# A transformer chain on one core: normalising the softmax on GpSimd before the transposes, with the bias of V moved to the output of P·V

## The chip, the cores and the metric

One Trainium2 chip, one of its cores. The metric is the device time of one execution of the whole program in microseconds; the median of several runs is compared. The engines are called PE (TensorE: matrix products and transposes), DVE (VectorE), ACT (ScalarE), POOL (GpSimd) and SP (the queue that issues the transfers) in the profile.

## The reference

The program computes a chain of two layers on 1024 tokens of width 512 in float32. Layer 0 is a gated feed-forward (half weight), an attention with 32 heads of 128, and the same feed-forward again; layer 1 is a quantised feed-forward, a linear "retrieval" attention, and the quantised feed-forward again. What matters here is the attention of layer 0:

```python
q = hidden_states @ Wq + bq
k = hidden_states @ Wk + bk
v = hidden_states @ Wv + bv
q = rms_norm(q, gq)
k = rms_norm(k, gk)
...
attn = jnp.einsum('bhqd,bhkd->bhqk', q.astype(jnp.float32), k.astype(jnp.float32)) * scale
attn = jax.nn.softmax(attn, axis=-1)
out = jnp.einsum('bhqk,bhkd->bhqd', attn, v.astype(jnp.float32))
out = out.transpose(0, 2, 1, 3).reshape(B, S, INNER).astype(hidden_states.dtype)
return out @ Wo + bo
```

## The kernel before

The activation `x` stays on chip as 8 tiles of 128 tokens by 512. Each stage is a block in which the five engines run their own instruction streams, ordered by semaphores; a wait holds everything behind it on its engine. Every float32 product is made of three TensorE products of a high and a low part (`hi` a rounded copy, `lo` the rest: x - hi), so each operand costs a copy for `hi`, mostly on ScalarE, and a subtraction for `lo`, on VectorE or GpSimd.

**The qkv stage** (`qkv_block`) runs over 8 groups of four heads, and in each over Q, K and V. The sync queue loads a weight chunk of 1 MB, ScalarE makes `w_hi`, VectorE `w_lo`. TensorE makes 8 units of 128x512 into four PSUM banks; VectorE takes each out into `res`, adding the bias: for Q and K, which are stored transposed, a column of `core.cols` (a pointer scalar, L737), for V a row of `bv` spread over the partitions (L734). The sync queue writes `res` to scratch memory. At its start the queue issues the loads of Wq, `bo`, the four columns, Wk, `bv` (2 MB as spread) and Wv in this order. VectorE waits for all columns and for `bv` behind its first split and ahead of the second.

**The attention stage** (`attention_block`) has 256 steps, one for each head and each of its 8 query tiles of 128. The loop's body holds 16 steps, two heads; `l` is the step within it, `p` the step in all. The scores of a step are 128 queries by 1024 keys. Each engine works at several lags of one pipeline:

- TensorE in step p: scores(p); the 8 transposes of the probabilities of p - 2 (`T_LAG`), released by exp; the product with Wo of p - 12 (`WO_LAG`); a quarter of the product P·V of p - 6 (`PV_LAG`). P·V covers four steps together, 512 queries (`J` counts these), and its output, transposed, is `y`.
- VectorE in step p: in every fourth step, at `OUT_LAG` 10, the low part of y from PSUM (L1062); the maximum of scores(p) (L1066); the bias of exp (L1068); two low parts of the transposed probabilities of p - 2 (L1076); the reciprocal of the row sum (L1081); the update of a tile of x with the Wo product of p - 12, multiplied by that step's reciprocal (L1090). Then what the next head needs: in step 0 of a head `kn` (L1040: k times its gain and its RMS factor), in step 3 the high part of q (L1046), in step 4 its low part (L1051).
- ScalarE in step p: in every fourth step the high part of y from PSUM (L996); the high parts of the transposed probabilities (L1004); exp with the row sum as its second output (L1011); high parts of k (step 1), V (step 7) and Wo (step 5) for the next head.
- GpSimd: only low parts: k in step 1, V in step 7, Wo in step 5 of each head (L948).

So the softmax is normalised last, in the update of x: probabilities stay unnormalised through P·V and Wo. The bias of V is in V itself.

## Time and profile before

| what | value |
| --- | --- |
| median of 3 runs | 2360.88 us (2360.17 to 2362.53) |
| the profiled execution, its own time | 2360.17 us |
| its span in the trace | 2358.3 us |
| mean granted TensorE clock | 0.989 |
| PE busy | 2279.7 us (97%) |
| DVE busy | 1639.2 us (70%) |
| ACT busy | 1095.7 us (46%) |
| POOL busy | 754.8 us (32%) |

The span runs from the first to the last instruction. Busy shares are means over all stages: the page's row of 40 slices shows DVE at 9 tenths or more from the 13th slice to the 29th, where attention runs, and at 3 to 8 in the others. Attention's maxima start from 663.0 us to 1765.7 us.

### The profile page before, as it was taken

The page shows a single profiled execution, that of the slowest core. Times are in us where ns is not written, and L with a number is a line of the kernel's source. Part 1 is how long each engine was busy: PE and PEld are TensorE (multiplying, and loading weights), DVE is VectorE, ACT ScalarE, POOL GpSimd, SP SyncE. Part 2 cuts the span into 40 slices and gives each one's busy share as a digit, 9 for nine tenths or more (in the row PEclk, how much of TensorE's full clock was granted, in tenths as well). Part 3 has the DMA queues.
Part 4 walks back from the last instruction along what each step waited for, and adds up shares of the span by engine and source line. Part 5 has one row for each costly group of instructions (what it writes and reads, how often), then busy time and mean ns, then how long its engine had stood idle before and what let it go on. Part 6 is the DMA issues. An engine that isn't in the chain of part 4 may idle for free. (4 is left out here: it accounts for less than half of the span.)

```text
span 2358.3 us, 34122 instructions
## 1 busy us (share of the span) xinstructions
PE 2279.7 (97%) x11044; PEld 1867.9 (79%) x11044; DVE 1639.2 (70%) x2677; ACT 1095.7 (46%) x1782; POOL 754.8 (32%) x705
## 2 busy tenths in 40 slices
PE   7799999999979999999999999999998999899998
PEld 5678888888768888888888888888886788687887
DVE  5533333333379999999999999999986565784665
ACT  3222222222156666666666666666663343352442
POOL 5533322222321111112112111111113466572465
PEclk9999999999999999999999999999999999899999
DMA  2234434344221111111111111111101121131210
GB/s 98 100 136 147 142 136 147 130 146 147 103 85 64 44 50 62 53 40 62 53 40 62 59 34 62 62 40 54 63 23 41 40 77 43 33 124 39 72 58 37
DMA packets 91493, 177.42 MB, mean 75 GB/s; under 512 B 8096, under 2 KB 40864, under 8 KB 87968
## 3 DMA queue, kind: packets, MB, share of 16 engines
q1 hardware_dynamic: 91424, 176.54, 21.8%
q8 instruction: 39, 0.64, 0.1%
q14 instruction: 30, 0.25, 0.0%
HBM read 124.08 MB, written 52.43 MB: 75 GB/s over the span
## 5 line engine op out<-in xcount | busy, mean ns | idle before, releaser
L1004 ACT ACTIVATE at_pT_hi<-ps 128x512 fp32r<-128x512 f32 x512 | 278.3, 597 | 253.0 <-PE ps L1136 252.8
L348 PE MATMUL ps<-ln_xT_hi,ln_xT_lo 128*128 128x512 f32 x1488 | 382.0, 392 | 0.0
L1011 ACT ACTIVATE at_probs<-ps,at_nbias,rms 128x1024 f32<-128x1024 f32 x256 | 309.3, 1208 | 147.9 <-DVE at_nbias L1068 145.1
L348 PEld LDWEIGHTS ps<-ln_xT_hi,ln_xT_lo 128*128 128x128 f32 x1488 | 279.5, 188 | 62.8
L1076 DVE TENSOR_TENSOR at_pT_lo<-ps,at_pT_hi 128x512 fp32r<-128x512 f32 x512 | 326.9, 680 | 1.6 <-ACT at_pT_hi L1004 1.6
L1066 DVE TENSOR_REDUCE at_maxes<-ps 128x1 f32<-128x1024 f32 x256 | 311.4, 1216 | 17.6 <-PE ps L348 15.7
L773 POOL TENSOR_TENSOR qkv_acc<-qkv_acc,qkv_sq 128x512 f32<-128x512 f32 x128 | 165.3, 1292 | 342.7 <-ACT qkv_sq L682 341.4
L1136 PE MATMUL ps<-ident,at_probs 128*128 128x128 f32 x2048 | 265.3, 272 | 3.7 <-DVE at_pT_lo L1076 3.7
L1136 PEld LDWEIGHTS ps<-ident,at_probs 128*128 128x128 f32 x2048 | 238.1, 140 | 38.5 <-issue 5.3
L682 ACT ACTIVATE qkv_sq<-qkv_res 128x512 f32<-128x512 f32 x128 | 80.9, 632 | 372.1 <-DVE qkv_res L737 369.4
L348 PE MATMUL ps<-ln_xT_hi,qkv_w_hi 128*128 128x512 f32 x496 | 197.4, 398 | 12.7 <-DVE qkv_res L737 12.7
L1161 PE MATMUL ps<-at_pT_hi,at_v_hi 128*128 128x512 f32 x512 | 205.6, 402 | 2.5 <-DVE at_y_lo L1062 1.7
L1161 PE MATMUL ps<-at_pT_hi,at_v_lo 128*128 128x512 f32 x512 | 201.2, 393 | 0.0
L1161 PE MATMUL ps<-at_pT_lo,at_v_hi 128*128 128x512 f32 x512 | 199.1, 389 | 0.0
L1090 DVE SCALAR_TENSOR_TENSOR x<-ps,at_rsums,x 128x512 f32<-128x512 f32 x256 | 192.0, 750 | 9.9 <-PE ps L348 3.1
L348 PE MATMUL ps<-ln_xT_hi,qkv_w_lo 128*128 128x512 f32 x496 | 197.1, 397 | 0.0
L348 PE MATMUL ps<-ln_xT_lo,qkv_w_hi 128*128 128x512 f32 x496 | 197.1, 397 | 0.0
L948 POOL TENSOR_TENSOR at_o_lo<-at_o_raw,at_o_hi 128x512 fp32r<-128x512 f32 x32 | 41.1, 1286 | 456.4 <-ACT at_o_hi L1025 456.4
L948 POOL TENSOR_TENSOR at_v_lo<-at_v_raw,at_v_hi 128x1024 fp32r<-128x1024 f32 x32 | 76.8, 2401 | 236.5 <-ACT at_v_hi L986 236.5
L948 POOL TENSOR_TENSOR ln_xT_hi<-kn,ln_xT_hi 128x1024 fp32r<-128x1024 f32 x31 | 74.2, 2395 | 202.3 <-ACT ln_xT_hi L981 202.3
L348 PE MATMUL ps<-ln_xT_hi,first_hi 128*128 128x512 f32 x296 | 120.0, 405 | 7.4 <-DVE ln_xT_lo L229 4.0
L348 PE MATMUL ps<-at_o_hi,at_y_hi 128*128 128x512 f32 x256 | 121.7, 475 | 4.7 <-DVE x L1090 4.3
(250 smaller groups left out, 4655.1 us busy)
## 6 DMA issues: line engine op xcount, KB each, us to landing
scratch_q<-qkv_res SPq DMA_DIRECT2D x64, 256.0 KB, 2.0
scratch_k<-qkv_res SPq DMA_DIRECT2D x64, 256.0 KB, 2.0
scratch_v<-qkv_res SPq DMA_DIRECT2D x64, 256.0 KB, 2.3
k_raw<-scratch_k SPq DMA_DIRECT2D x32, 512.0 KB, 4.1
q_raw<-scratch_q SPq DMA_DIRECT2D x32, 512.0 KB, 5.1
at_v_raw<-scratch_v SPq DMA_DIRECT2D x32, 512.0 KB, 3.2
qkv_w<-in_Wq SPq DMA_DIRECT2D x8, 1024.0 KB, 4.9
qkv_w<-in_Wk SPq DMA_DIRECT2D x8, 1024.0 KB, 4.9
```

Of the source, the lines that this page charges most:

```text
L348: last = nc.tensor.matmul(out, s, m, start=(start and n == 0), stop=(stop and n == len(terms) - 1))
L682: nc.scalar.activation(sq[:, u % 2, :], res[u % 4][:], ACT.Square).then_inc(sq_done, 1)
L773: nc.gpsimd.tensor_tensor(part, part, sq[:, u % 2, :], ALU.add).then_inc(acc_done, 1)
L948: nc.gpsimd.tensor_tensor(dst, a, b, ALU.subtract).then_inc(done, 1)
L1004: nc.scalar.activation(pT2[jp][0][:, 4 * b:4 * b + 4, w * P:(w + 1) * P], T_BANKS[:, b * HALF:(b + 1) * HALF].rearrange("p (k n) -> p k n" ...
L1011: nc.scalar.activation(probs[l % 4][:], scores(l)[:], ACT.Exp, bias=nbias[:, l % 4:l % 4 + 1], scale=rq[:, l % NT:l % NT + 1], accum_out=s ...
L1066: nc.vector.reduce_max(maxes[:, l % 4:l % 4 + 1], scores(l)[:], AX.X).then_inc(s_max, 1)
L1076: nc.vector.tensor_tensor(pT2[jp][1][out], T_BANKS[:, b * HALF:(b + 1) * HALF].rearrange("p (k n) -> p k n", k=4), pT2[jp][0][out], ALU.su ...
L1090: nc.vector.scalar_tensor_tensor(out=x[:, tile, :], in0=core.bank(WO_BANK), scalar=rsums[:, c:c + 1], in1=x[:, tile, :], op0=ALU.mult, op1 ...
L1136: last = nc.tensor.transpose(T_BANKS[:, k * P:(k + 1) * P], probs[(l - T_LAG) % 4][:, k * P:(k + 1) * P], core.ident[:])
L1161: last = nc.tensor.matmul(core.bank(PV_BANK), a[:, k, :], b[:, k, :], start=(c == 0 and n == 0), stop=(c == 3 and n == len(terms) - 1))
```

## The change

The probabilities are normalised as soon as their sums are known: a new GpSimd pass per step multiplies the 128x1024 tile by the reciprocal, in place, and the transposes wait for it (`norm_done`) instead of for exp. The update of x becomes a plain addition. The bias of V is no longer added to V; since normalised probabilities sum to one, it is added to the output of P·V, as a column per head. For this VectorE takes that output into a new tile `y`, ScalarE makes its high part from there, later in its step, and GpSimd its low part, which VectorE made before. The PSUM bank of P·V is free when `y` is taken. The bias is loaded as a fifth column instead of a spread row.

```diff
--- before.py
+++ after.py
@@ -78,7 +78,7 @@
         self.k_raw, self.q_raw, self.kn = (ctx.enter_context(nc.sbuf_tensor(n, [P, TOK], F32))
                                            for n in ("k_raw", "q_raw", "kn"))
         self.cols = {n: ctx.enter_context(nc.sbuf_tensor(f"col_{n}", [P, HEADS], F32))
-                     for n in ("bq", "bk", "gq", "gk")}
+                     for n in ("bq", "bk", "bv", "gq", "gk")}
 
     def semaphore(self, name):
 
@@ -584,7 +584,6 @@
         acc = [sb(f"acc{t}", [P, TOK]) for t in (Q, K)]
         ones = sb("ones", [P, P])
         bo = sb("bo", [P, DM])
-        bv = sb("bv", [P, INNER])
         ms, sd, r0, corr, rs = (sb(n, [P, 2, NT]) for n in ("ms", "sd", "r0", "corr", "rs"))
         diag = sb("diag", [P, NT, P])
         w_in = [sem(f"w_in{t}") for t in range(3)]
@@ -594,7 +593,7 @@
         sq_done, acc_done, sums_done, ms_done, sd_done, rs_done, diag_done, spread_done, rms_done = (
             sem(n) for n in ("sq_done", "acc_done", "sums_done", "ms_done", "sd_done", "rs_done", "diag_done",
                              "spread_done", "rms_done"))
-        k_in, q_in, bo_in, bv_in = sem("k_in"), sem("q_in"), sem("bo_in"), sem("bv_in")
+        k_in, q_in, bo_in = sem("k_in"), sem("q_in"), sem("bo_in")
         kn_done, k0_hi_done = sem("kn_done"), sem("k0_hi_done")
 
         AT_SUMS, AT_SPREAD = 1, 3
@@ -626,7 +625,6 @@
             for n in core.cols:
                 sp.dma_start(core.cols[n][:], ins[n]).then_inc(core.cols_in, 16)
             load(0, K)
-            sp.dma_start(bv[:], ins["bv"].partition_broadcast(P)).then_inc(bv_in, 16)
 
             def body(g):
                 for t in (Q, K, V):
@@ -718,7 +716,6 @@
 
             split(0, Q)
             v.wait_ge(core.cols_in, 16 * len(core.cols))
-            v.wait_ge(bv_in, 16)
 
             def body(g):
                 for t in (Q, K, V):
@@ -731,8 +728,7 @@
 
                         wait(v, sq_done, g * 16 + max(min(t * UNITS + u - 3, 16), 0))
                         if t == V:
-                            nc.vector.tensor_tensor(res[u % 4][:], core.bank(u % 4), bv[:, bass.ds(g * HALF, HALF)],
-                                                    ALU.add).then_inc(res_done, 1)
+                            nc.vector.tensor_copy(res[u % 4][:], core.bank(u % 4)).then_inc(res_done, 1)
                         else:
                             nc.vector.tensor_scalar(res[u % 4][:], core.bank(u % 4),
                                                     bias[t][:, bass.ds(g * GROUP + u // 2, 1)], None, ALU.add)\
@@ -855,23 +851,23 @@
         o2 = pair("o", [P, DM])
         pT2 = pair("pT", [P, NT, HALF])
         y2 = pair("y", [P, HALF])
+        y = sb("y", [P, HALF])
         probs = [sb(f"probs{i}", [P, TOK]) for i in range(4)]
-        maxes, nbias, sums = (sb(n, [P, 4]) for n in ("maxes", "nbias", "sums"))
-        rsums = sb("rsums", [P, BODY])
+        maxes, nbias, sums, rsums = (sb(n, [P, 4]) for n in ("maxes", "nbias", "sums", "rsums"))
         k_in, q_in, v_in, o_in = (sem(f"{n}_in") for n in ("k", "q", "v", "o"))
         kn_done = sem("kn_done")
         k_hi, k_lo, q_hi, q_lo, v_hi, v_lo, o_hi, o_lo = (
             sem(f"{n}_done") for n in ("k_hi", "k_lo", "q_hi", "q_lo", "v_hi", "v_lo", "o_hi", "o_lo"))
-        s_scores, s_max, s_bias, s_exp, s_rsum = (
-            sem(n) for n in ("scores_done", "max_done", "bias_done", "exp_done", "rsum_done"))
+        s_scores, s_max, s_bias, s_exp, s_rsum, s_norm = (
+            sem(n) for n in ("scores_done", "max_done", "bias_done", "exp_done", "rsum_done", "norm_done"))
         s_T, s_pT_hi, s_pT_lo = sem("transposed"), sem("pT_hi_done"), sem("pT_lo_done")
-        s_pv, s_y_hi, s_y_lo = sem("pv_done"), sem("y_hi_done"), sem("y_lo_done")
+        s_pv, s_y, s_y_hi, s_y_lo = sem("pv_done"), sem("y_done"), sem("y_hi_done"), sem("y_lo_done")
         s_wo, s_added = sem("wo_done"), sem("added")
         prefetch = Prefetch(core, ctx, "at", following)
         ln = LayerNorm(core, ctx, "at", (2, 3), prefetch, ahead)
         block = core.open_block(ctx)
         rk, rq = core.rms[:, 0:TOK], core.rms[:, TOK:TOK + NT]
-        gq, gk = core.cols["gq"], core.cols["gk"]
+        gq, gk, bv = core.cols["gq"], core.cols["gk"], core.cols["bv"]
         T_BANKS, PV_BANK, WO_BANK = core.ps[2], 6, 7
 
         def scores(l):
@@ -954,6 +950,13 @@
                 part_lo(v2[hp][1][:], v_raw[:], v2[hp][0][:], v_lo, h + 1, v_hi)
 
             def step(i, l):
+                p = BODY * i + l
+                if exists(i, l):
+
+                    pool.wait_ge(s_rsum, p + 1)
+                    nc.gpsimd.tensor_tensor(probs[l % 4][:], probs[l % 4][:],
+                                            rsums[:, l % 4:l % 4 + 1].broadcast_to([P, TOK]), ALU.mult)\
+                        .then_inc(s_norm, 1)
                 h, hp, there = next_head(i, l)
                 if l % NT == 1 and there:
                     k_part(h, hp)
@@ -964,6 +967,9 @@
                 if l % NT == 5 and exists(i, l):
                     hh, par = 2 * i + l // NT, l // NT
                     part_lo(o2[par][1][:], o_raw[:], o2[par][0][:], o_lo, hh + 1, o_hi)
+                if l % 4 == OUT_LAG % 4 and exists(i, l, OUT_LAG):
+                    J, jp, _, _ = lagging(i, l, OUT_LAG)
+                    part_lo(y2[jp][1][:], y[:], y2[jp][0][:], s_y_lo, J + 1, s_y_hi)
                 if last_heads(i) and l == 12:
                     prefetch.low(pool, nc.gpsimd)
                 if final(i, l) is not None:
@@ -989,11 +995,6 @@
 
             def step(i, l):
                 p = BODY * i + l
-                if l % 4 == OUT_LAG % 4 and exists(i, l, OUT_LAG):
-                    J, jp, _, _ = lagging(i, l, OUT_LAG)
-                    act.wait_ge(s_pv, J + 1)
-                    wait(act, s_wo, 4 * (J - 1))
-                    nc.scalar.activation(y2[jp][0][:], core.bank(PV_BANK), ACT.Copy).then_inc(s_y_hi, 1)
                 if exists(i, l, T_LAG):
                     q = p - T_LAG
                     J, jp, _, w = lagging(i, l, T_LAG)
@@ -1011,6 +1012,11 @@
                     nc.scalar.activation(probs[l % 4][:], scores(l)[:], ACT.Exp, bias=nbias[:, l % 4:l % 4 + 1],
                                          scale=rq[:, l % NT:l % NT + 1], accum_out=sums[:, l % 4:l % 4 + 1])\
                         .then_inc(s_exp, 1)
+                if l % 4 == OUT_LAG % 4 and exists(i, l, OUT_LAG):
+                    J, jp, _, _ = lagging(i, l, OUT_LAG)
+                    act.wait_ge(s_y, J + 1)
+                    wait(act, s_wo, 4 * (J - 1))
+                    nc.scalar.activation(y2[jp][0][:], y[:], ACT.Copy).then_inc(s_y_hi, 1)
                 h, hp, there = next_head(i, l)
                 if l % NT == 1 and there:
                     k_split(h, hp)
@@ -1057,10 +1063,12 @@
             def step(i, l):
                 p = BODY * i + l
                 if l % 4 == OUT_LAG % 4 and exists(i, l, OUT_LAG):
-                    J, jp, _, _ = lagging(i, l, OUT_LAG)
-                    v.wait_ge(s_y_hi, J + 1)
-                    nc.vector.tensor_tensor(y2[jp][1][:], core.bank(PV_BANK), y2[jp][0][:], ALU.subtract)\
-                        .then_inc(s_y_lo, 1)
+                    J, _, _, _ = lagging(i, l, OUT_LAG)
+                    head = 2 * i + (l - OUT_LAG) // NT
+                    v.wait_ge(s_pv, J + 1)
+                    wait(v, s_y_lo, J)
+                    nc.vector.tensor_scalar(y[:], core.bank(PV_BANK), bv[:, bass.ds(head, 1)], None, ALU.add)\
+                        .then_inc(s_y, 1)
                 if exists(i, l):
                     v.wait_ge(s_scores, p + 1)
                     nc.vector.reduce_max(maxes[:, l % 4:l % 4 + 1], scores(l)[:], AX.X).then_inc(s_max, 1)
@@ -1078,17 +1086,15 @@
                             pT2[jp][0][out], ALU.subtract).then_inc(s_pT_lo, 1)
                 if exists(i, l):
                     v.wait_ge(s_exp, p + 1)
-                    nc.vector.reciprocal(rsums[:, l:l + 1], sums[:, l % 4:l % 4 + 1]).then_inc(s_rsum, 1)
+                    nc.vector.reciprocal(rsums[:, l % 4:l % 4 + 1], sums[:, l % 4:l % 4 + 1]).then_inc(s_rsum, 1)
                 if exists(i, l, WO_LAG):
                     _, jp, _, w = lagging(i, l, WO_LAG)
-                    tile, c = jp * 4 + w, (l - WO_LAG) % BODY
+                    tile = jp * 4 + w
                     if final(i, l) is not None:
                         ln.vector_first(v, final(i, l))
                     v.wait_ge(s_wo, p - WO_LAG + 1)
-                    v.wait_ge(s_rsum, p - WO_LAG + 1)
                     wait(v, s_added, p - WO_LAG)
-                    nc.vector.scalar_tensor_tensor(out=x[:, tile, :], in0=core.bank(WO_BANK), scalar=rsums[:, c:c + 1],
-                                                   in1=x[:, tile, :], op0=ALU.mult, op1=ALU.add)\
+                    nc.vector.tensor_tensor(x[:, tile, :], core.bank(WO_BANK), x[:, tile, :], ALU.add)\
                         .then_inc(s_added, 1)
                     if final(i, l) is not None:
                         v.wait_ge(s_added, STEPS - NT + final(i, l) + 1)
@@ -1129,7 +1135,7 @@
                     last.then_inc(s_scores, 1)
                 if exists(i, l, T_LAG):
                     q = p - T_LAG
-                    pe.wait_ge(s_exp, q + 1)
+                    pe.wait_ge(s_norm, q + 1)
                     for b in range(2):
                         wait(pe, s_pT_lo, 2 * (q - 1) + b + 1)
                         for k in range(4 * b, 4 * b + 4):
@@ -1150,7 +1156,7 @@
                     J, jp, hp, c = lagging(i, l, PV_LAG)
                     if c == 0:
                         pe.wait_ge(s_pT_lo, 8 * J + 8)
-                        wait(pe, s_y_lo, J)
+                        wait(pe, s_y, J)
                         if jp == 0:
                             pe.wait_ge(v_lo, 2 * i + (l - PV_LAG) // NT + 1)
                     terms = []
@@ -1735,7 +1741,7 @@
         "Wq": chunks(a["L0_attn_Wq"]), "Wk": chunks(a["L0_attn_Wk"]), "Wv": chunks(a["L0_attn_Wv"]),
         "Wq_first": c(blocks(a["L0_attn_Wq"])[:, :, :CHUNK // KB]),
         "Wo": c(a["L0_attn_Wo"].reshape(HEADS, HD, DM)), "bo": c(a["L0_attn_bo"]),
-        "bq": cols(a["L0_attn_bq"]), "bk": cols(a["L0_attn_bk"]), "bv": c(a["L0_attn_bv"]),
+        "bq": cols(a["L0_attn_bq"]), "bk": cols(a["L0_attn_bk"]), "bv": cols(a["L0_attn_bv"]),
         "gq": cols(a["L0_attn_gq"]), "gk": cols(a["L0_attn_gk"]),
         "wgu": paired(padded(a["L1_ffn_w_gate"]), padded(a["L1_ffn_w_up"])),
         "wdT": padded(a["L1_ffn_w_down"].T).reshape(IB, P, DM),
```

## Rows read from the trace of the kernel before

**Rows 1.** Table by stretches: steady attention; busy us of each engine, granted clock, DMA share, GB/s
```profile
700.00:1740.00 1040.00, 1039.05 (x5488) 866.06 (x5488) 951.82 (x1581) 664.82 (x1102) 180.84 (x90) 1.00 0.16 53
```

**Rows 2.** Timeline of TensorE in attention: start us, us, engine, line, operation
```profile
1206.52 1.54 PE L348 MATMUL ps<-ln_xT_hi,ln_xT_lo 128*128 128x512 f32 x6
...
1210.85 1.54 PE L348 MATMUL ps<-ln_xT_hi,ln_xT_lo 128*128 128x512 f32 x6
```

**Rows 3.** Timeline of VectorE in attention, in brackets its idle time and the releaser
```profile
1228.95 0.16 DVE L1081 RECIPROCAL at_rsums<-at_sums 128x1 f32<-128x1 f32 x1 [0.17 <-ACT at_probs L1011]
1229.14 0.75 DVE L1090 SCALAR_TENSOR_TENSOR x<-ps,at_rsums,x 128x512 f32<-128x512 f32 x1
...
1251.21 1.28 DVE L1040 SCALAR_TENSOR_TENSOR kn<-k_raw,col_gk,rms 128x1024 f32<-128x1024 f32 x1
1252.40 1.22 DVE L1066 TENSOR_REDUCE at_maxes<-ps 128x1 f32<-128x1024 f32 x1
...
1255.23 0.16 DVE L1081 RECIPROCAL at_rsums<-at_sums 128x1 f32<-128x1 f32 x1 [0.17 <-ACT at_probs L1011]
...
1277.21 0.17 DVE L1081 RECIPROCAL at_rsums<-at_sums 128x1 f32<-128x1 f32 x1 [0.17 <-ACT at_probs L1011]
1277.32 0.75 DVE L1090 SCALAR_TENSOR_TENSOR x<-ps,at_rsums,x 128x512 f32<-128x512 f32 x1
1277.99 1.21 DVE L1066 TENSOR_REDUCE at_maxes<-ps 128x1 f32<-128x1024 f32 x1
```

**Rows 4.** Groups of instructions: busy us, mean ns of one, idle before and its releasers
```profile
L1066 DVE TENSOR_REDUCE at_maxes<-ps 128x1 f32<-128x1024 f32 x256 | 311.4, 1216 | 17.6 <-PE ps L348 15.7
...
L1090 DVE SCALAR_TENSOR_TENSOR x<-ps,at_rsums,x 128x512 f32<-128x512 f32 x256 | 192.0, 750 | 9.9 <-PE ps L348 3.1 <-DVE at_rsums L1081 0.7
...
L948 POOL TENSOR_TENSOR ln_xT_hi<-kn,ln_xT_hi 128x1024 fp32r<-128x1024 f32 x31 | 74.2, 2395 | 202.3 <-ACT ln_xT_hi L981 202.3
...
L1062 DVE TENSOR_TENSOR at_y_lo<-ps,at_y_hi 128x512 fp32r<-128x512 f32 x64 | 44.3, 692 | 21.7 <-ACT at_y_hi L996 18.9
```

**Rows 5.** Timeline of all engines at the start of the qkv stage
```profile
110.29 1.91 ACT L665 ACTIVATE qkv_w_hi<-qkv_w 128x2048 fp32r<-128x2048 f32 x1 [3.22 <-DMA qkv_w<-in_Wk]
115.20 2.75 DVE L694 TENSOR_TENSOR qkv_w_lo<-qkv_w,qkv_w_hi 128x2048 fp32r<-128x2048 f32 x1 [5.40 <-DMA qkv_bv<-in_bv]
...
118.76 0.76 PE L348 MATMUL ps<-ln_xT_hi,qkv_w_hi 128*128 128x512 f32 x1 [12.65 <-DVE qkv_res L737]
```

**Rows 6.** Timeline of VectorE and GpSimd in the retrieval stage and in ffn1
```profile
2066.40 1.29 POOL L1522 TENSOR_TENSOR rt_wo<-rt_wo 128x512 f32<-128x512 f32 x1
2066.47 1.77 DVE L1594 TENSOR_TENSOR rt_sig<-rt_sig,rt_r 128x512 f32<-128x512 f32 x1
...
2067.65 2.01 POOL L1510 TENSOR_TENSOR rt_w_lo<-first_raw,rt_w_hi 128x642 fp32r<-128x642 f32 x1
...
2205.31 1.22 DVE L1350 TENSOR_TENSOR first_lo<-first_raw,first_hi 128x1024 fp32r<-128x1024 f32 x1
...
2205.47 2.21 POOL L1222 TENSOR_TENSOR f1b_nearest<-f1b_nearest,f1b_over 128x512 f32<-128x512 f32 x1 [5.38 <-DVE f1b_over L1215]
```

**Rows 7.** Four lines of VectorE by themselves: duration ns min/median/max, first and last start
```profile
L1068 DVE TENSOR_SCALAR at_nbias<-at_maxes,rms x256: 212/214/218, 664.3 to 1766.9; 128x1 f32<-128x1 f32 x128
...
L1046 DVE TENSOR_SCALAR ln_xT_lo<-q_raw,col_gq x32: 733/744/754, 657.9 to 1717.6; 128x1024 fp32r<-128x1024 f32 x32
...
L1212 DVE TENSOR_SCALAR f1b_nearest<-f1b_magnitude x30: 414/419/1378, 2204.2 to 2352.0; 128x512 f32<-128x512 f32 x30
...
L1215 DVE TENSOR_TENSOR f1a_over<-f1a_nearest,f1a_magnitude x30: 691/692/1941, 1889.3 to 2041.3; 128x512 f32<-128x512 f32 x30
```

**Rows 8.** Timeline at the start of attention
```profile
665.95 1.27 DVE L1040 SCALAR_TENSOR_TENSOR kn<-k_raw,col_gk,rms 128x1024 f32<-128x1024 f32 x1
...
667.38 1.03 PE L1136 MATMUL ps<-ident,at_probs 128*128 128x128 f32 x8
```

**Rows 9.** Timeline of TensorE at the end of attention
```profile
1787.34 0.47 PE L348 MATMUL ps<-at_o_hi,at_y_hi 128*128 128x512 f32 x1 [2.47 <-DVE x L1090]
```

## The prediction

> **What bounds the kernel now.** I began with the page's busy shares: TensorE is busy 97% of the span, VectorE 70%, ScalarE 46%, GpSimd 32%. These are means over stages, so I next took the table by stretches. In the steady part of the attention stage [rows 1] the reader is to see two numbers: TensorE 1039 of 1040 us, but VectorE 952 of 1040, and GpSimd only 181. Attention sets the pace by TensorE, with VectorE right behind it. The timeline gives the pace of a step (one query tile of one head): the scores products begin 4.33 us apart [rows 2], 34.6 us for a head of 8 steps.
>
> The timeline of VectorE gives the other side [rows 3]. From the maximum of a step to its reciprocal it takes 2.83 us (1252.40 to 1255.23), then 0.11 to the update of x and 0.67 more to the next maximum: 3.61 us. In the first half of the loop's body the gap behind the reciprocal is 0.19 instead (1228.95 to 1229.14). To this come three long operations per head: `kn` and the low part of q, 1.28 each, and the high part of q, 0.74. The groups of instructions show what VectorE had to spare [rows 4]: 17.6 us of idle time ahead of 256 maxima, 0.55 us per head; and 18.9 us in which it waited for ScalarE's high part of y, 0.59 per head.
>
> **What the change costs and gives, part by part.**
>
> *bv in the qkv stage.* The second `w_lo` split (K's) waited 5.40 us and started at 115.20, put down to the bv transfer; its other input was ready at 112.20 (110.29 + 1.91) [rows 5]. The first result, behind it on VectorE, released TensorE at 118.76. Without the 2 MB transfer the split can start at 112.3; the fifth column load puts the next issues of the sync queue some 0.5 later, and Wk may land that much later. I take -2.7 us (bounds 0, if Wk becomes the late one, and -3.0, the whole distance from 112.20). The eviction of V without the add stays one VectorE pass from PSUM, in a stage in which VectorE waits for TensorE.
>
> *VectorE's own saving in attention.* The update of x loses its pointer scalar: 751 to the 692 of a plain tensor_tensor of that size (0.750 and 0.692 in [rows 4]), 8 x 0.06 = 0.48 per head. The new `y` costs 0.75 where `y_lo` cost 0.69: +0.12 per head for two. It waits for TensorE alone, so the 0.59 go. Slack per head: 0.55 + 0.48 + 0.59 - 0.12 = 1.50 us. TensorE's 4.33 us per step don't change, so the saving gives no time; it is only room.
>
> *The new GpSimd work.* The normalisation is a two-input pass over 128x1024. The low part of k is the same size and form and takes 2.395 us [rows 4]; I take 2.40, since the broadcast operand is still read (bounds 1.3, as for half the elements in [rows 6], should it count as one input, and 3.1, the point named below). Per head 8 x 2.40 + k and v 4.8 + o 1.29 + two `y_lo` 2.58 = 27.9 us of 34.6. It fits. Its latency too: exp ends before the reciprocal, the pass ends 2.64 us after the reciprocal (0.16 reciprocal, 0.08 hand-over, 2.40), some 5.5 us after the step's maximum began, and the transposes come two steps, 8.66 us, after the scores. So a plain step hides it, even with one more 2.4 us GpSimd operation ahead. ScalarE's `y_hi` only moves behind exp, on an engine with 36% idle in [rows 1].
>
> *What the longer GpSimd work does to VectorE.* Here is the cost. GpSimd and some VectorE operations exclude each other [rows 6]: `rt_sig` (two SBUF inputs) starts at 2066.47, 0.07 after a GpSimd pass that ends at 2067.69, and ends at 2068.24, 0.55 after it, taking 1.77 instead of 0.69. The GpSimd pass dispatched at 2067.65 then ends late in its turn. The other way round, a pass dispatched at 2205.47 ends 1.15 after VectorE's operation (2206.53). So an operation is held whole until the other ends, and then runs some 0.14 short of its full time. The tensor_scalar from SBUF to SBUF is held too: 419 ns as a median, up to 1378; the two-input one 692, up to 1941 [rows 7]. Not held are the tiny ones: the bias of exp keeps 212 to 218 ns in all 256, though GpSimd was active in a sixth of that stage [rows 1, 7]. The maxima and PSUM evictions have one SBUF operand at most. What is left per head is `kn`, q high (744 for 1024 elements, the fast form) and q low. Before, GpSimd's passes lay elsewhere and none was held (1.28 each, [rows 3]). Now each of the three stands right behind the x update, 0.72 us after a reciprocal whose own normalisation starts 0.24 after it and holds until 2.64: a plain collision costs 2.64 - 0.72 - 0.14 = 1.8 us.
>
> Walk one head in a regime where VectorE is late, from the end of `kn` (0), all by the durations above. GpSimd: the held normalisation ends 2.25, the next is released at 2.99 and ends 5.4, k low 7.75, normalisation 10.1, `y_lo` 11.36; the normalisation of step 3 is dispatched at 11.32. VectorE: maximum -0.08, reciprocals 2.75, 6.97 (with `y`), 10.52, and q high asks at 11.24. So it comes 0.08 us ahead of the pass: held 0.12, net nothing. In the first half of the body each step has 0.08 more behind the reciprocal, it asks at 11.48, and loses: held until the pass ends, net 2.0. Then, in either case: q low meets the idle GpSimd's normalisation of step 4 in the plain way, net 1.8; `kn` meets v low, which ends 0.6 after it asks, net 0.5. Sum per head: 2.3 if q high wins, 4.3 if it loses. Less the slack of 1.50: +0.8 or +2.8 us per head. Two steps of lead don't absorb it: it recurs every head, and the transposes need the low parts of the step before, so TensorE can be ahead of VectorE by about 2.1 us once, not per head. Heads alternate between the halves of the body, so I take the mean, 1.8, times 31 preparations of a next head: +56 us (bounds +25 and +87).
>
> A page's rule bears on this race. The Trainium skill, GPSIMD Engine Reference, section Performance versus the Vector engine, has 4497 ns for a tensor_tensor of 2048 fp32, so an estimate of 2.25 for 1024. By it GpSimd's chain of passes would end before q high asks in each head, and the time would be that of "q high always loses" below; the trace's 2.395 for this size differs, and I go by it. The skill, SBUF — State Buffer, section Who interferes with whom, calls this an exclusive lock for two-input and 2-port operations, in which issue order decides who blocks; the held operations above agree.
>
> *Ends of attention.* At the start VectorE's first `kn` runs 665.95 to 667.22 and the first transposes began at 667.38 [rows 8]; the first normalisation now runs behind it to 669.5: +2.1 (bounds 0, 4.8 for two passes). At the end TensorE waited 2.47 us for an x update that stood behind `y_lo` on VectorE [rows 9]; `y` comes earlier there, but y's low part takes a longer way (0.75 + 0.6 + 1.29 against 0.6 + 0.69). I take -1 (bounds -2, +1.4).
>
> **Sum.** Against the profiled execution's 2360.2 us (0.7 below the median of the runs): -2.7 + 56 + 2.1 - 1 = +54.4, so 2415 us.
>
> **Rivals.**
> - *q high always wins*: 2360.2 + 25 - 1.6 = 2384. For it: 0.08 us decides, and one wait less per step may close the gap behind the reciprocal.
> - *q high always loses*: 2360.2 + 87 - 1.6 = 2446. For it: any GpSimd pass some 0.1 us quicker, or a slower VectorE step.
> - *Not slower*: the held time stays within the slack. This has one place, q low at 1.8 net and `kn` at 0.5, and the point is 1.50 net per head. If the normalisation took 1.3 instead of 2.4 the plain collision would be 2.64 - 1.1 - 0.72 - 0.14 = 0.7, and with 0.5 for `kn` and nothing for q high the total 1.2: TensorE stays the bound and the time is 2360.2 - 2.7 + 2.1 - 1 = 2358.6. Against it: nothing shows a two-input pass of GpSimd at that rate.
> - *Gain at the start only*: no hold at all, and TensorE's slow spell in the qkv stage also goes; some 5 us, 2355. Little speaks for it.
> - *GpSimd becomes the bound*: its 27.9 us and the 3.3 us in which it is held itself reach the 36.4 us of the slower head when a pass takes 3.1 (8 x 0.7 more). At 3.0 the three collisions have already grown by 0.6 each: 1.8 + 1.8 = 3.6 per head, 2360.2 + 31 x 3.6 - 1.6 = 2470, and upward from there.
>
> **Chances.** Mixture 0.42; always wins 0.20; always loses 0.18; not slower 0.12; GpSimd bound 0.05; gain 0.03. The range 2375 to 2465 holds the first three, 0.80, with some 10 to 20 us for the errors of their terms. A measurement tells 0.2% (4.7 us) from no change: slower 0.85, within 0.2% 0.12 (the 2358.6 case lies in it), faster 0.03.
>
> **What would show it.** `kn`, q high and q low at means of about 1.8, 1.8 and 3.1 us where they were 1.28, 0.74 and 1.28, with ends just behind GpSimd's; the normalisation at about 2.4 with some longer records; VectorE's idle time ahead of the maxima near zero; TensorE idle in attention, some 1.8 us per head; K's split in the qkv stage at 112.3 to 112.7. Wrong would be: those three at their old lengths, GpSimd busy without gaps (then it is the bound), or TensorE waiting for the normalisation at every step.

## The result and the profile after

The changed kernel takes 2423.7 us (median of 4 runs, 2422.68 to 2427.15) against 2360.76 (4 runs of the kernel before on the same chip, 2360.17 to 2362.53): ratio 1.0267, 95% interval 1.0253 to 1.0282, or +63 us. The profiled execution took 2423.64, against the 2360.17 of the one before.

The page has PE 2308.4 us (95%), DVE 1737.5 (72%), ACT 1094.3 (45%), POOL 1318.2 (54%). The stretch of [rows 1], after:

```profile
700.00:1740.00 1040.00, 1002.62 (x5152) 812.08 (x5153) 979.48 (x1484) 625.20 (x1039) 662.31 (x366) 1.00 0.15 50
```

The granted clock is full in both. TensorE's busy time falls by 3.5%, but the count of its products falls from 5488 to 5152, by 6.1%: go by the count, as modelled ends of pipelined products count part of a wait as busy. The lines by themselves place it. Attention's maxima are L1066 before, L1074 after; `kn`, q high and q low are L1046, L1052 and L1057:

```profile
L1074 DVE TENSOR_REDUCE at_maxes<-ps x256: 1203/1212/1225, 663.1 to 1832.9; 128x1 f32<-128x1024 f32 x128
...
L1046 DVE SCALAR_TENSOR_TENSOR kn<-k_raw,col_gk,rms x31: 1268/2484/2701, 666.0 to 1769.3; 128x1024 f32<-128x1024 f32 x31
...
L1052 DVE TENSOR_SCALAR ln_xT_lo<-q_raw,col_gq x32: 753/1912/2000, 657.9 to 1783.1; 128x1024 fp32r<-128x1024 f32 x32
...
L1057 DVE SCALAR_TENSOR_TENSOR ln_xT_lo<-q_raw,col_gq,ln_xT_lo x32: 1267/2486/2548, 658.7 to 1788.5; 128x1024 fp32r<-128x1024 f32 x32
...
L957 POOL TENSOR_TENSOR at_probs<-at_probs,at_rsums x256: 1883/1894/2880, 666.2 to 1836.0; 128x1024 f32<-128x1024 f32 x128
```

From the start of the first maximum to that of the last it is 1169.8 us instead of 1102.7: +67.1, beside +64.7 of the whole span. So attention holds all of the loss. Three operations of each head, and only these, last 1.2 us longer at the median, and the new pass takes 1.89 us. The timelines of the two engines show one head (start us, us; in brackets the idle time):

```profile
1286.36 2.66 DVE L1046 SCALAR_TENSOR_TENSOR kn<-k_raw,col_gk,rms 128x1024 f32<-128x1024 f32 x1
...
1299.45 0.16 DVE L1089 RECIPROCAL at_rsums<-at_sums 128x1 f32<-128x1 f32 x1 [0.17 <-ACT at_probs L1012]
1299.53 0.69 DVE L1097 TENSOR_TENSOR x<-ps,x 128x512 f32<-128x512 f32 x1
1300.14 2.00 DVE L1052 TENSOR_SCALAR ln_xT_lo<-q_raw,col_gq 128x1024 fp32r<-128x1024 f32 x1
...
1305.57 2.53 DVE L1057 SCALAR_TENSOR_TENSOR ln_xT_lo<-q_raw,col_gq,ln_xT_lo 128x1024 fp32r<-128x1024 f32 x1
```

```profile
1283.67 2.42 POOL L944 TENSOR_TENSOR at_v_lo<-at_v_raw,at_v_hi 128x1024 fp32r<-128x1024 f32 x1
1286.03 1.91 POOL L957 TENSOR_TENSOR at_probs<-at_probs,at_rsums 128x1024 f32<-128x1024 f32 x1
...
1299.69 1.89 POOL L957 TENSOR_TENSOR at_probs<-at_probs,at_rsums 128x1024 f32<-128x1024 f32 x1 [0.31 <-DVE at_rsums L1089]
1305.12 1.89 POOL L957 TENSOR_TENSOR at_probs<-at_probs,at_rsums 128x1024 f32<-128x1024 f32 x1 [3.54 <-DVE at_rsums L1089]
```

Each of the three asks while a pass runs and ends a fixed time behind it: `kn` at 1289.02, 1.08 us after 1287.94; q high at 1302.14, 0.56 after 1301.58; q low at 1308.10, 1.09 after 1307.01. TensorE's waits are in its groups:

```profile
L1142 PE MATMUL ps<-ident,at_probs 128*128 128x128 f32 x2048 | 273.1, 275 | 25.6 <-DVE at_pT_lo L1084 20.6 <-POOL at_probs L957 4.8
...
L348 PE MATMUL ps<-at_o_hi,at_y_hi 128*128 128x512 f32 x256 | 124.0, 485 | 23.5 <-DVE x L1097 23.2
```

It waits for VectorE's next low parts and for its next x update, what stands behind a held operation, and little for the pass itself (4.8 us).

### The profile page after: what moved, and what is told of

Read it like the earlier page. It is cut to its first block and busy times, and to the rows that moved or that the text cites. A ratio compares the mean times of both kernels' runs of the same rounds, so it can differ in the third digit from the quotient of the medians.

```text
span 2423.0 us, 34736 instructions
## 1 busy us (share of the span) xinstructions
PE 2308.4 (95%) x11044; PEld 1867.0 (77%) x11044; DVE 1737.5 (72%) x2677; ACT 1094.3 (45%) x1782; POOL 1318.2 (54%) x1025
## 5 line engine op out<-in xcount | busy, mean ns | idle before, releaser
L957 POOL TENSOR_TENSOR at_probs<-at_probs,at_rsums 128x1024 f32<-128x1024 f32 x256 | 488.6, 1909 | 429.4 <-DVE at_rsums L1089 429.4
L1074 DVE TENSOR_REDUCE at_maxes<-ps 128x1 f32<-128x1024 f32 x256 | 310.8, 1214 | 20.0 <-PE ps L348 19.9
L1142 PE MATMUL ps<-ident,at_probs 128*128 128x128 f32 x2048 | 273.1, 275 | 25.6 <-DVE at_pT_lo L1084 20.6
L1097 DVE TENSOR_TENSOR x<-ps,x 128x512 f32<-128x512 f32 x256 | 176.9, 691 | 3.9 <-PE ps L348 3.1
L348 PE MATMUL ps<-at_o_hi,at_y_hi 128*128 128x512 f32 x256 | 124.0, 485 | 23.5 <-DVE x L1097 23.2
L733 DVE TENSOR_SCALAR qkv_res<-ps,col_bq 128x512 f32<-128x512 f32 x64 | 47.8, 750 | 110.6 <-PE ps L348 109.3
L1167 PEld LDWEIGHTS ps<-at_pT_hi,at_v_hi 128*128 128x128 f32 x512 | 96.1, 188 | 29.7 <-issue 6.4
```

What stands on the lines that cost most here:

```text
L348: last = nc.tensor.matmul(out, s, m, start=(start and n == 0), stop=(stop and n == len(terms) - 1))
L733: nc.vector.tensor_scalar(res[u % 4][:], core.bank(u % 4), bias[t][:, bass.ds(g * GROUP + u // 2, 1)], None, ALU.add)\
L957: nc.gpsimd.tensor_tensor(probs[l % 4][:], probs[l % 4][:], rsums[:, l % 4:l % 4 + 1].broadcast_to([P, TOK]), ALU.mult)\
L1074: nc.vector.reduce_max(maxes[:, l % 4:l % 4 + 1], scores(l)[:], AX.X).then_inc(s_max, 1)
L1097: nc.vector.tensor_tensor(x[:, tile, :], core.bank(WO_BANK), x[:, tile, :], ALU.add)\
L1142: last = nc.tensor.transpose(T_BANKS[:, k * P:(k + 1) * P], probs[(l - T_LAG) % 4][:, k * P:(k + 1) * P], core.ident[:])
```

## The experiments

"Stretch" is that time from the first to the last maximum, in the profiled execution; 31.9 heads lie in it (255 steps by 8). Four of the kernels compute something else, as their expectations say: off_path, write_only and full_pass leave out the scaling by the reciprocal, and bias_only adds the bias of V to unnormalised values. The medians of the kernel before on the chips used were 2363.67 (for off_path, write_only, wait3 and wait2), 2361.51 (for wait1, bias_only, norm_only and full_pass) and 2363.31 (for y_tile, bv_late and best).

| kernel | median us | ratio to before, 95% | stretch us |
| --- | --- | --- | --- |
| before | | 1 | 1102.7 |
| after | 2423.7 | 1.0267 [1.0253, 1.0282] | 1169.8 |
| off_path | 2425.12 | 1.0262 [1.0242, 1.0283] | 1171.3 |
| write_only | 2353.12 | 0.9959 [0.9944, 0.9974] | 1097.4 |
| wait3 | 2349.42 | 0.9940 [0.9923, 0.9957] | 1093.9 |
| wait2 | 2363.10 | 1.0001 [0.9992, 1.0011] | 1108.7 |
| wait1 | 2397.62 | 1.0148 [1.0131, 1.0165] | 1141.7 |
| bias_only | 2347.50 | 0.9945 [0.9928, 0.9961] | 1092.0 |
| norm_only | 2455.52 | 1.0396 [1.0379, 1.0414] | 1196.8 |
| full_pass | 2458.94 | 1.0413 [1.0392, 1.0434] | 1203.2 |
| y_tile | 2352.15 | 0.9960 [0.9947, 0.9974] | 1093.5 |
| bv_late | 2358.40 | 0.9981 [0.9972, 0.9990] | 1100.8 |
| best | 2346.02 | 0.9934 [0.9921, 0.9948] | 1093.5 |

**off_path: does the pass cost by its latency?** The rival to "held operations" was that the transposes now wait for a longer chain.

```diff
+wait(pool, s_norm, p)
-nc.gpsimd.tensor_tensor(probs[l % 4][:], probs[l % 4][:],
+nc.gpsimd.tensor_tensor(spare, probs[l % 4][:],
                         rsums[:, l % 4:l % 4 + 1].broadcast_to([P, TOK]), ALU.mult)
...
+wait(act, s_norm, p - 3)
...
-pe.wait_ge(s_norm, q + 1)
+pe.wait_ge(s_exp, q + 1)
```

> The changed kernel with the same GpSimd pass per step, reading the same tiles, but writing into a spare tile, and with the transposes released by exp as before. The probabilities stay unnormalised: the scaling by the reciprocal is left out of the output. Exclusion theory (VectorE's k and q operations are held by the pass, 3.5 us net per head against 1.5 us of slack): the pass still holds them, so the time stays at 2418 to 2426 us, with kn near 2.4 us, q high near 1.9 and q low near 2.4. Latency theory (the loss comes from transposes that wait for the pass): the time falls back to 2355 to 2363 us.

It stays at 2425: the transposes no longer wait for the pass, and it costs the same. Only exp still waits for it, for the pass of four steps earlier, which has to have read the tile that exp overwrites; in the trace that comes to 3.0 us in all. `kn`, q high and q low are held as in the changed kernel (medians 2427, 1911, 2485 ns). Latency is out.

**write_only: is it what GpSimd does with its inputs?** The pass is replaced by a product of one column and two fills; the transposes are released by exp, and the two added waits are those of off_path.

```diff
-nc.gpsimd.tensor_tensor(probs[l % 4][:], probs[l % 4][:],
-                        rsums[:, l % 4:l % 4 + 1].broadcast_to([P, TOK]), ALU.mult)
+nc.gpsimd.tensor_tensor(spare3[:], probs[l % 4][:, 0:1], rsums[:, l % 4:l % 4 + 1], ALU.mult)
+nc.gpsimd.memset(spare, 1.0)
+nc.gpsimd.memset(spare2[:], 1.0)
...
-pe.wait_ge(s_norm, q + 1)
+pe.wait_ge(s_exp, q + 1)
```

> As the kernel before this one in the list, but the GpSimd pass is replaced by one tiny product of one column and two fills (128x1024 and 128x512), 0.2 + 0.95 + 0.5 = 1.6 us that write and read nothing. The scaling is left out of the output. If the exclusion covers any GpSimd work, kn, q high and q low are each held to about 1.84 - 0.72 = 1.1 us and the head loses 3 x 1.0 - 1.5 = 1.5 us, some 2405 us. If it is the reading that excludes a two-input operation, kn and q low keep 1.28 us, only q high (the fast form, with both ports) may be held, about 1.0 us, which is under the slack: 2355 to 2361 us. The latency theory also gives 2355 to 2361, but no held operation at all.

The three lines by themselves:

```profile
L1052 DVE SCALAR_TENSOR_TENSOR kn<-k_raw,col_gk,rms x31: 1265/1276/1500, 663.2 to 1696.3; 128x1024 f32<-128x1024 f32 x31
...
L1058 DVE TENSOR_SCALAR ln_xT_lo<-q_raw,col_gq x32: 753/1561/1643, 655.1 to 1709.3; 128x1024 fp32r<-128x1024 f32 x32
L1063 DVE SCALAR_TENSOR_TENSOR ln_xT_lo<-q_raw,col_gq,ln_xT_lo x32: 1267/1276/1283, 655.9 to 1714.4; 128x1024 fp32r<-128x1024 f32 x32
```

And the groups of the two fills:

```profile
L962 POOL MEMSET ln_xn<- 128x1024 f32 x256 | 244.5, 955 | 0.0
...
L963 POOL MEMSET at_spare<- 128x512 f32 x256 | 134.7, 526 | 0.0
```

The two operations with two SBUF inputs are free beside fills; the fast tensor_scalar with one is still held, 1.56 us for 0.74. So there are two kinds of collision here: two-input operations collide with a GpSimd pass that reads, the fast form with a fill too. The Trainium skill, SBUF — State Buffer, section Who interferes with whom, says both: a VectorE instruction with two SBUF inputs contends with a GpSimd one that reads SBUF and not with one that only writes, and the 2-port modes contend with GpSimd at all. These rows agree, if the tensor_scalar of 0.74 us is in such a mode, as its speed suggests.

**wait3, wait2, wait1: take the collisions away one by one.** GpSimd's pass of the step waits until VectorE has done the operation that it would hold. The three waits stand ahead of the passes of steps 0, 3 and 4 of a head; wait2 has the first two, wait1 the first alone.

```diff
 pool.wait_ge(s_rsum, p + 1)
+nh, _, more = next_head(i, l)
+if l % NT == 0 and more:
+    pool.wait_ge(kn_done, nh)
+if l % NT == 3 and more:
+    pool.wait_ge(q_hi, nh + 1)
+if l % NT == 4 and more:
+    pool.wait_ge(q_lo, nh + 1)
```

> The changed kernel, whole computation; GpSimd's pass of the steps 0, 3 and 4 of a head first waits until VectorE's kn, q high and q low of that step are done, so that it comes later by 0.7 to 1.3 us and can't hold them. Exclusion theory: the three return to 1.28, 0.74 and 1.28 us, TensorE is the bound again and the time is 2355 to 2362 us. Latency theory: the normalised probabilities come still later, so the time stays at 2420 us or rises.

> As wait3, but only for kn and q high; q low still collides (held 1.15 us net per head). If the slack of VectorE is 1.5 us per head, one collision is hidden and the time is that of wait3 within 5 us. If the holds counted in full without slack, it would be 31 x 1.15 = 36 us above wait3.

> As wait3, but only kn is protected; q high and q low collide (2.3 us net per head). One held operation cost 14 us over wait3, three cost 74. If the loss is the sum of the holds less a fixed slack near 0.7 us per head, two give 31 x (2.3 - 0.7) = 50 us over wait3, 35 over before; if the steps share the slack unevenly, anything between 30 and 50 over wait3. The latency theory says no difference to wait3.

wait3 has all of the change, all 256 passes included, and is 74 us faster than it, and faster than the kernel before. Its stretch of [rows 1]:

```profile
700.00:1740.00 1040.00, 1039.65 (x5537) 877.50 (x5536) 949.60 (x1596) 677.32 (x1117) 711.17 (x392) 1.00 0.16 53
```

And the group of its maxima:

```profile
L1081 DVE TENSOR_REDUCE at_maxes<-ps 128x1 f32<-128x1024 f32 x256 | 312.5, 1221 | 44.7 <-PE ps L348 43.7
```

GpSimd is busier than in the changed kernel (711 us for 662), TensorE back at 1039.65, with 5537 products where [rows 1] has 5488. This settles the cause: the cost is the three held operations. The steps between the four kernels give a price for each hold:

| held per head | kernel | idle ahead of maxima | PE waits for x | PE waits for pT_lo | stretch | step per head |
| --- | --- | --- | --- | --- | --- | --- |
| none | wait3 | 44.7 | 2.4 | 0 | 1093.9 | |
| q low, 1.14 | wait2 | 25.9 | 8.3 | 1.5 | 1108.7 | 0.46 |
| and q high, 1.14 | wait1 | 25.8 | 12.2 | 19.1 | 1141.7 | 1.04 |
| and `kn`, 1.22 | after | 20.0 | 23.2 | 20.6 | 1169.8 | 0.88 |

(The held time is the mean of the line less its mean when free, in us: 2.41 - 1.28, 1.88 - 0.74, 2.49 - 1.28.) Even the first hold costs 0.46 us of its 1.14, though VectorE had 1.4 us of idle time per head (44.7 us over 32 heads). That idle time is not where it is needed. Summed by step over the steady heads of wait3, it lies ahead of the maxima of the steps 0 (0.67 us per head), 3 (0.20) and 7 (0.34), with 0.03 at step 4 and none elsewhere. q low stands at the end of step 4: the two results behind its hold are what TensorE wants next, and with it held (wait2) the idle time at step 7 is gone and that at step 0 is 0.38, so it absorbs 0.6 us and no more.

**bias_only and norm_only: the two halves of the change.** bias_only is the change without the pass, with the old update of x by the reciprocal; norm_only is the kernel before with the pass and the plain update.

```diff
 # bias_only, against the change
-pool.wait_ge(s_rsum, p + 1)
-nc.gpsimd.tensor_tensor(probs[l % 4][:], probs[l % 4][:],
-                        rsums[:, l % 4:l % 4 + 1].broadcast_to([P, TOK]), ALU.mult).then_inc(s_norm, 1)
...
 # norm_only, against the kernel before
+pool.wait_ge(s_rsum, p + 1)
+nc.gpsimd.tensor_tensor(probs[l % 4][:], probs[l % 4][:],
+                        rsums[:, l % 4:l % 4 + 1].broadcast_to([P, TOK]), ALU.mult).then_inc(s_norm, 1)
...
```

> The change without its normalisation: no GpSimd pass, transposes released by exp, x updated with the reciprocal as before; the bias moved, y taken out by VectorE, its low part on GpSimd, bv as a column. The bias then meets unnormalised probabilities, so its scaling is left out. Exclusion theory: nothing is held, the time is that of wait3, 0.6% below the kernel before (-10 to -16 us): some 4 us from the start of the qkv stage, some 9 from TensorE's waits of about 0.22 us at each new P.V product, which the early take-out of y removes. If these waits were nothing, only the 4 us would be seen.

> The kernel before with the normalisation alone: GpSimd pass, transposes behind it, plain update of x; bias of V, y's parts and the bv load stay as before. Exclusion theory: three operations held as in the changed kernel (3.4 us net per head), but VectorE also keeps its wait for ScalarE at y_lo (0.59 per head): worse than the changed kernel by 31 x 0.5 = 15 us and the 4 us of the qkv stage, +75 to +90 us over before. If the loss came from the new way of y instead, it would be within 10 us of before.

bias_only is 14 us faster than before, norm_only 94 us slower; together +80, not +63. The 17 us between are an interaction: where y is still taken out in two readings, every delay of VectorE reaches TensorE by one way more. In norm_only the P·V products wait 14.9 us for `at_y_lo`; in the kernel before it was 1.7:

```profile
L1164 PE MATMUL ps<-at_pT_hi,at_v_hi 128*128 128x512 f32 x512 | 207.4, 405 | 15.0 <-DVE at_y_lo L1067 14.9
```

Of the -14, some 3 to 4 us are the bv load, and the rest shows in two timelines of TensorE, first the kernel before, where a new P·V product follows a Wo product:

```profile
1221.98 0.39 PE L348 MATMUL ps<-at_o_lo,at_y_hi 128*128 128x512 f32 x1
1222.21 0.40 PE L348 MATMUL ps<-at_o_hi,at_y_lo 128*128 128x512 f32 x1
1222.66 0.47 PE L1161 MATMUL ps<-at_pT_hi,at_v_hi 128*128 128x512 f32 x1
1222.97 0.39 PE L1161 MATMUL ps<-at_pT_lo,at_v_hi 128*128 128x512 f32 x1
```

and then bias_only:

```profile
1202.16 0.39 PE L348 MATMUL ps<-at_o_hi,at_y_lo 128*128 128x512 f32 x1
1202.39 0.39 PE L1164 MATMUL ps<-at_pT_hi,at_v_hi 128*128 128x512 f32 x1
```

Products start 0.23 us apart; before, the first of a new P·V came 0.45 behind the last Wo product, though no idle time is written beside it, and the next 0.31 behind that. TensorE there waits for VectorE's second reading of the bank (`at_y_lo`, 1221.82 to 1222.51). Two P·V products begin in each head. If all 64 were delayed by 0.30 us, it would be 19 us; the stretch shows 10.7. The starts in the two traces settle it. What the two spacings have above 0.23 us each comes to 9.2 us over the 64 places in the kernel before, and to nothing in bias_only. Of these 9.2 us, 8.8 lie at the second P·V product of a head, 0.17 and 0.30 us by turns in the steady heads; the first loses 0.01 to 0.03. So one place per head waits, not two. The same sum is 28.3 us in norm_only and 1.8 in the changed kernel. So the holds add 19 us at these places where y is taken out in two readings and 2 where it is taken in one: that is the interaction of 17 us, and the reason why norm_only's 94 exceed the 75 to 90 expected.

**full_pass: does the length of the pass matter?** The second operand is a tile of ones instead of the broadcast column, so this kernel doesn't normalise.

```diff
-nc.gpsimd.tensor_tensor(probs[l % 4][:], probs[l % 4][:],
-                        rsums[:, l % 4:l % 4 + 1].broadcast_to([P, TOK]), ALU.mult)
+nc.gpsimd.tensor_tensor(probs[l % 4][:], probs[l % 4][:], spare, ALU.mult)
...
+nc.gpsimd.memset(spare, 1.0).then_inc(s_ones, 1)
```

> The changed kernel whose GpSimd pass multiplies by a tile of ones of full width instead of by the broadcast reciprocal: the same work, two full operands, so 2.40 us instead of 1.89; the division by the row sum is left out. This is the pass that the prediction assumed. Each collision then costs 1.65 net instead of 1.15. If all three stay, 31 x 1.5 = 46 us more than the changed kernel (+105 to +115 over before); if q high wins its race in half or all of the heads, as the prediction's walk has it, +50 to +85.

```profile
L959 POOL TENSOR_TENSOR at_probs<-at_probs,ln_xn 128x1024 f32<-128x1024 f32 x256 | 638.2, 2493 | 310.5 <-DVE at_rsums L1092 310.5
...
L1060 DVE SCALAR_TENSOR_TENSOR ln_xT_lo<-q_raw,col_gq,ln_xT_lo 128x1024 fp32r<-128x1024 f32 x32 | 92.5, 2890 | 0.0
...
L1055 DVE TENSOR_SCALAR ln_xT_lo<-q_raw,col_gq 128x1024 fp32r<-128x1024 f32 x32 | 80.5, 2515 | 2.9 <-PEq L569 2.9
...
L1049 DVE SCALAR_TENSOR_TENSOR kn<-k_raw,col_gk,rms 128x1024 f32<-128x1024 f32 x31 | 60.3, 1945 | 0.0
```

And one head's race of q high in its timelines:

```profile
1320.20 2.40 POOL L959 TENSOR_TENSOR at_probs<-at_probs,ln_xn 128x1024 f32<-128x1024 f32 x1
...
1320.45 2.70 DVE L1055 TENSOR_SCALAR ln_xT_lo<-q_raw,col_gq 128x1024 fp32r<-128x1024 f32 x1
```

The full operand makes the pass 2.39 us (a plain one in its timeline; the mean has those that VectorE holds) where the broadcast one takes 1.89. Held time rises from 3.50 to 0.67 + 1.77 + 1.61 = 4.05 us per head, and the median to 2459, +97, between the two outcomes expected. The stretch grows by 33.4 us over the changed kernel, 1.05 per head, for only 0.55 more of held time; where the other half comes from stays open. The order flips for one of the three: `kn` now asks first in 21 of its 31 records (1.31 us at 1307.58) and holds the pass behind it (3.39 at 1307.76). q high is still held in all but 4 of its 32 records, in the steady heads by passes that start only 0.07 to 0.26 us ahead of it. The Trainium skill, GPSIMD Engine Reference, section Performance versus the Vector engine, has 4497 ns for a tensor_tensor of 2048 fp32, half of which, an estimate for this size, is 2.25 us. The trace has 2.39 for two full operands and 1.89 with one broadcast, and the measurement decides.

**y_tile, bv_late, best: can the gain be had without the pass?** y_tile takes y out of its bank by one VectorE copy, with the parts made from the copy; bv_late only moves a wait; best has both, and Wk loaded right behind Wq.

```diff
 # y_tile (VectorE; ScalarE and GpSimd then read y)
 ...
-v.wait_ge(s_y_hi, J + 1)
-nc.vector.tensor_tensor(y2[jp][1][:], core.bank(PV_BANK), y2[jp][0][:], ALU.subtract).then_inc(s_y_lo, 1)
+v.wait_ge(s_pv, J + 1)
+nc.vector.tensor_copy(y[:], core.bank(PV_BANK)).then_inc(s_y, 1)
 ...
 # bv_late
-v.wait_ge(bv_in, 16)
...
 if t == V:
+    if u == 0 and isinstance(g, int) and g == 0:
+        v.wait_ge(bv_in, 16)
```

> The kernel before, with only the take-out of y rearranged as in the change: VectorE copies y out of the P.V bank in one operation (0.69 us), TensorE's next P.V product waits for that copy, and the high and low parts are made later by ScalarE and GpSimd from the copy. No pass, no bias moved, bv loaded as before. Theory (TensorE stood about 0.2 us at each new P.V product for the second of two readings of that bank, and this is what the change gained outside its pass): the stretch from the first to the last maximum goes from 1102.7 us to 1092 to 1095, the hi,hi P.V products go from 402 ns to about 390, and the median is 9 +- 2 us below the kernel before, with the start of the qkv stage unchanged. Rival (TensorE is bound by its own products, or the gain came from the bias being moved): within 2 us of the kernel before.

> The kernel before, with only the wait for the 2 MB load of bv moved from ahead of VectorE's first K split to ahead of its first eviction of a V unit. Theory: the K split starts where ScalarE's high part ends (112.3 to 112.7 us on the clock of the profile of before) instead of 115.2, TensorE restarts 2.5 to 3 us earlier, and the median is 3 +- 1.5 us lower, as the ends of this stage are not covered by anything later. Rival (the stall only moves the wait to the first V unit or into attention): within 1 us of the kernel before.

> Both of the parts that gained, without the pass: y taken out by one VectorE copy, the wait for bv only ahead of the first V unit, and Wk loaded right after Wq, bv last. Theory (the two gains lie in different stages and add): 9 from attention and 4 to 5 from the start of the qkv stage, so 13 to 15 us below the kernel before, about 2346 to 2349 us, level with the change without its pass (2347.5 against 2361.5) or 1 to 2 us better, and 75 us below the change. Rival (one of them is hidden behind the other or the early Wk load holds up Wq): less than 10 us.

All three gained as the theory has it, by somewhat more than it says: y_tile 11.2 us by medians (9.5 by its ratio) for 9, bv_late 4.9 (4.5) for 3, best 17.3 (15.6) for 13 to 15. y_tile's stretch, 1093.5, is in the expected span, but its hi,hi P·V products have a mean of 398 ns, not 390; a mean of modelled durations was a poor sign for that wait. In bv_late the K split starts at 112.90 and TensorE restarts at 116.04, 14.94 us after the block's first load, against 18.42 before, 14.41 in the changed kernel and 13.36 in best:

```profile
112.90 2.33 DVE L694 TENSOR_TENSOR qkv_w_lo<-qkv_w,qkv_w_hi 128x2048 fp32r<-128x2048 f32 x1 [2.17 <-ACT qkv_w_hi L665]
...
116.04 0.77 PE L348 MATMUL ps<-ln_xT_hi,qkv_w_hi 128*128 128x512 f32 x1 [9.16 <-DVE qkv_res L738]
```

The gain of bv_late has to be read from its medians: one profiled execution can hide it. There TensorE's lead lasts, at 3.3 us, until near the end of the qkv stage, and 3.2 of it go in the last products, as the granted clock falls to its lower level (1.2 GHz) for some 7 us. The same stretch in bv_late and in the kernel before:

```profile
631.00:638.00 7.00, 7.00 (x24) 5.95 (x24) 0.00 (x0) 0.00 (x0) 0.00 (x0) 0.53 0.03 10
...
631.00:638.00 7.00, 7.00 (x48) 6.35 (x47) 1.16 (x2) 0.00 (x0) 0.00 (x0) 1.00 0.27 85
```

TensorE is busy throughout in both, and for 500 us ahead of it, but runs 24 products for 48. The profiles of the kernel before, y_tile, write_only and the changed kernel lack this spell, and the other kernels' have one of 3 to 7 us there. What brings it is not shown; it lies outside the stretches in the table.

best, at 2346.02 us, beats the kernel before by 17 us and the change by 78.

## Why the prediction came out, step by step

The forecast of 2415 and its range held the 2423.7, and the mechanism was the one named: operations of VectorE held by the normalisation. Several of its terms were off, and that 2415 came within 9 us is luck in good part: full_pass has the pass of 2.4 us that the prediction assumed, and it took 2458.94 us, 97 above the kernel before where the forecast has 54.

- *bv in the qkv stage, -2.7.* Right in kind, and short: the restart came 4.0 us earlier and the first maximum 3.1, both measured from the block's first load; the split started at 114.34 in an execution in which that load was issued 3.2 us later (103.53 for 100.34), so its place in [rows 5] can't be compared directly. bv_late alone gives 3.5 at the restart.
- *"VectorE's saving gives no time".* This step failed. It took TensorE's 4.33 us per step [rows 2] as its own products alone. They held waits for the low part of y that the profile doesn't show as idle. The waits, 9.2 us in all, lie at one P·V product per head. The new take-out of y removes them: the stretch is 9.2 us shorter in y_tile and 10.7 in bias_only. The sum lacked this term.
- *The pass, 2.40.* Mis-sized: 1.89, inside the bounds. A broadcast operand is cheaper than the full one of L948 in [rows 4].
- *The plain collision, net 1.8, `kn` 0.5.* Measured 1.14, 1.14 and 1.22 of held time. The shorter pass takes 0.5 from a plain collision; `kn` is not helped by v low as the walk had it, since a pass follows v low (1286.03) and `kn` waits that out too.
- *The race of q high, one half of the body each.* This step failed: q high lost in every steady head (median 1912 ns of 32; only the first three records are shorter, 753, 1607 and 1241). The walk had GpSimd busy until 11.32 with a chain of passes of 2.40 each; with 1.89 it is free, the pass starts 0.24 us behind its own reciprocal (1299.69) and so always ahead of q high (1300.14). But the length of the pass is not all: in full_pass, with 2.39, q high loses as well in nearly all heads, there by 0.07 to 0.26 us. The walk gave it a lead of 0.08 in half of them, less than it could tell: in the head shown VectorE stood idle for 0.34 us, until TensorE had made the scores of the maximum at 1316.92, which the walk leaves out. The rival "q high always loses" had the order right. Its size, +87, was for the long pass: with that the stretch grew by 100.5 us (full_pass), with the short one by 67.1.
- *Slack of 1.50 per head.* Too large. Measured against wait3, the three holds of 3.50 us cost 2.38 per head, so 1.12 was absorbed. Idle time before one kind of instruction was counted as if it could be used at any place. With "TensorE can be ahead of VectorE by about 2.1 us" the prediction gave the reason why a hold isn't spread; the price even of a single one, 0.46, shows that the real lead is smaller still.
- *Sum of attention, +56 and the ends +1.1.* The parts: +76 us for the three holds (2.38 by 31.9, from wait3's stretch to that of the change) and -9 from the free P·V bank make +67. The sum of +54.4 comes within 9 us of the +63.5 because the misses have opposite signs: -9 for the bank, +12 for the slack, and +6 for the holds themselves, 3.50 per head against 3.3, the mean of the walk's 2.3 and 4.3.
- *Ends.* The first transposes began at 669.08 instead of 667.38 [rows 8]: +1.7 for +2.1. At the other end the last Wo product starts 30.5 us behind the last maximum, for 32.3: -1.8, for -1, with TensorE's wait for x down from 2.47 to 1.33 us. The rest of the span behind it, outside attention, was 0.8 us shorter.

Of what should have shown it: `kn` 2.49, q high 1.88 and q low 2.41 us were seen for 1.8, 1.8 and 3.1; ends just behind GpSimd's, yes; the normalisation 1.9, not 2.4; idle time ahead of the maxima near zero, no: 20.0 us, about that of [rows 4]; TensorE idle 1.8 per head: 37.4 us in the 1040 of the table, about 28 heads of 36.7 us, so 1.3, while the stretch shows 2.1.

## What to carry to other kernels

Before giving GpSimd a new pass, list the VectorE operations with two SBUF inputs or in the fast form, and see whether one of them always falls in the same place of the period: such a collision recurs each time, and one wait that lets VectorE's operation go first can remove it: here three such waits gave back 74 us. Idle time on an engine is cover only if it lies behind the delayed operation and ahead of the next result that the bounding engine wants. And a busy share of 100% doesn't prove that the bounding engine waits for nothing: compare the spacing of its starts. Here they showed that a PSUM bank freed by one reading instead of two was worth 9 us.

## What the runs showed of the hardware

- A GpSimd product of 128x1024 fp32 with one operand broadcast from a column: 1.89 us; with two full operands 2.39. Fills: 0.955 us for 128x1024 and 0.526 for 128x512.
- A fill holds the fast tensor_scalar, and through two fills in a row: q high asked at 1258.07, the fills ran 1257.75 to 1258.71 and 1258.64 to 1259.17, and it ended at 1259.71, 0.54 us after the second.
- The same pass gives very different totals by its order alone: 1093.9 us of stretch with the three waits, 1169.8 without.
